# Sampling offsets read back block by block, in transfers of four partitions

**Trace summary.** The page is one execution under the profiler, slowest core; times in us unless marked ns, Lnnn a source line. Parts: engine busy times, 40 slices in busy tenths (PEclk is TensorE's granted clock), DMA queues, the critical chain, the costliest instruction groups (busy, mean ns, idle before and its releaser), DMA issues.

```text
span 790.7 us, 12062 instructions
## 1 busy us (share of the span) xinstructions
PE 692.5 (88%) x4179; PEld 376.7 (48%) x4179; DVE 464.1 (59%) x766; ACT 287.2 (36%) x519; POOL 273.9 (35%) x228
## 2 busy tenths in 40 slices
PE   8981999899998899985579999999938878999996
PEld 4441888443333433342234444333403436888884
DVE  1114999245546655549989975555476573544552
ACT  1114600025661356527640002566171123454440
POOL 4000475110001411219929961001103405666641
PEclk7995999989999999999989999999879989999999
DMA  8377300100100010002100001011000048777734
GB/s 220 89 138 160 125 1 1 54 0 22 27 20 14 0 28 20 23 10 94 49 2 0 1 28 26 20 27 44 0 0 1 0 127 282 242 236 234 240 116 85
DMA packets 41955, 55.48 MB, mean 70 GB/s; under 512 B 11376, under 2 KB 32496, under 8 KB 41904
## 3 DMA queue, kind: packets, MB, share of 16 engines
q1 hardware_dynamic: 35520, 49.62, 22.2%
q0 software_dynamic: 2496, 3.84, 1.4%
q10 hardware_dynamic: 3888, 1.36, 0.8%
HBM read 46.21 MB, written 13.31 MB: 75 GB/s over the span
## 4 chain that ended last, share of the span: by engine, by line
PE 54%; DVE 26%; issue 6%; DMA 6%; POOL 4%; ACT 2%; ACTq 1%; SPq 0%; DVEq 0%; POOLq 0%
PE psall L926 11%; PE psall L932 11%; PE psall L1161 7%; DVE ARENA L1573 6%; DVE ARENA L1605 4%; PE psall L985 4%; PE psall L1183 4%; PE psall L920 2%; POOL ARENA L662 2%; PE psall L1150 2%; DVE ARENA L1470 2%; POOL RSTD L592 2%; PE psall L885 2%; PE psall L1000 1%; PE psall L871 1%
## 5 line engine op out<-in xcount | busy, mean ns | idle before, releaser
L705 ACT ACTIVATE SQ<-psall 128x512 f32<-128x512 f32 x16 | 9.6, 597 | 191.3 <-PE psall L885 191.3
L719 ACT ACTIVATE GELT<-psall,B 128x512 f32<-128x512 f32 x96 | 58.1, 688 | 33.7 <-PE psall L926 33.6
L1378 DVE SCALAR_TENSOR_TENSOR HWTT<-psall,B,HWTT 128x512 f32<-128x512 f32 x48 | 36.0, 751 | 56.2 <-PE psall L932 55.5
L871 PE MATMUL psall<-CST 128*128 128x512 f32 x136 | 69.0, 653 | 0.0
L926 PE MATMUL psall<-Z,EW 64*128 64x512 f32 x256 | 66.0, 635 | 0.0
L1161 PE MATMUL psall<-ARENA 64*128 64x128 f32 x468 | 62.4, 280 | 2.1 <-DMA ARENA<-w_rows 1.3
L592 POOL TENSOR_TENSOR RSTD<-VEPS,NEGHALF 128x8 f32<-128x8 f32 x16 | 26.0, 1643 | 109.5 <-DVE VEPS L1237 101.0
L1681 DVE TENSOR_TENSOR ARENA<-ARENA,psall 128x512 f32<-128x512 f32 x39 | 26.8, 688 | 60.5 <-ACT ARENA L853 58.7
L1161 PEld LDWEIGHTS psall<-ARENA 64*128 64x128 f32 x468 | 55.0, 187 | 5.0 <-ACT ARENA L836 2.5
L662 POOL TENSOR_TENSOR ARENA<-ARENA 128x1024 f32<-128x1024 f32 x21 | 50.5, 2405 | 18.6 <-DVE ARENA L1605 17.2
L1605 DVE TENSOR_TENSOR ARENA<-ARENA,psall 128x1024 f32<-128x1024 f32 x48 | 54.4, 1206 | 3.8 <-ACT psall L788 3.8
(11 more groups left out here) (253 smaller groups left out, 1323.3 us busy)
## 6 DMA issues: line engine op xcount, KB each, us to landing
ARENA<-w_rows SPq DMA_DIRECT2D x39, 576.0 KB
EW<-in_experts SPq DMA_DIRECT2D x24, 128.5 KB, 2.1
w_rows<-in_swiglu SPq DMA_DIRECT2D x2, 1536.0 KB
z_rows<-ARENA SPq DMA_DIRECT2D x4, 512.0 KB, 5.4
ARENA<-v_scratch SPq DMA_DIRECT2D x32, 55.0 KB
conv_scratch<-ARENA SPq DMA_DIRECT2D x4, 432.0 KB
ARENA<-conv_scratch SPq DMA_DIRECT2D x8, 216.0 KB, 6.9
EW<-in_experts SPq DMA_DIRECT2D x24, 64.0 KB, 1.8
```

The lines of the kernel that those rows point to most:

```text
L719: act.activation(GEL[u % 8], PS[u % 4][:], ACT.Gelu, bias=B1[:, bass.ds(i * 8 + (m * 16 + (u // 8) * 2 + chunk), 1)]).then_inc(S["gelu_don ...
L871: nc.tensor.matmul(PS[bank][:], IDENT, CST[:, 0:BLK], start=True, stop=True, skip_group_check=True)
```

**Old kernel.**

| | before |
|---|---|
| median of 3 runs | 789.57 us (786.25 to 791.89) |
| the profiled execution, its own time | 792.51 us |
| span of the profiled execution | 790.7 us |
| PE busy | 692.5 us (88%) |
| DVE busy | 464.1 us (59%) |
| ACT busy | 287.2 us (36%) |
| POOL busy | 273.9 us (35%) |
| all DMA packets | 41955, 55.48 MB |

**Computes.**

```python
def _L0_conv_ref(input_features, Wq, Wk, Wv, off_w, off_b, attn_w, attn_b, Wo):
    v = jnp.einsum('oc,nchw->nohw', Wv, x)
    offsets = _conv2d(x, off_w, off_b)                  # 8 x (8*9*2) x 16 x 16
    aw = jax.nn.sigmoid(_conv2d(x, attn_w, attn_b))     # 8 x (8*9) x 16 x 16
    off = offsets.reshape(N, HEADS, K2, 2, Ho, Wo_sp)
    gx = gx_base[None, None, None, None, :] + off[:, :, :, 0] * (2.0 / W)
    gy = gy_base[None, None, None, :, None] + off[:, :, :, 1] * (2.0 / H)
    ...                                                 # floor, four corners, weights
    sampled = corner(y0, x0, wy0 * wx0) + corner(y0, x1, wy0 * wx1) + corner(y1, x0, wy1 * wx0) + corner(y1, x1, wy1 * wx1)
    head_out = jnp.einsum('nhckxy,nhkxy->nhcxy', sampled, awr)
    return jnp.einsum('oc,nchw->nohw', Wo, combined)

x = x + _L0_conv_ref(_ln_c(x), ...)
...                                                     # experts 0, mixer 1, experts 1, mixer 2, experts 2, mixer 3, experts 3
```

**Modification.** The input's second half is loaded by ScalarE's queue, ahead of the constants. Each block of the convolution result is stored half by half and read back once its two stores have landed, in loads of four partitions (32 loads where there were 8). The packing of the weights waits until all loads of `OFF` have landed. TensorE runs three warm-up matmuls where it ran two. `BLK` is 512, `NB` and `HALVES` are 2, `HEADS` is 8, `HPIX` is 128, `RAW_PER_HEAD` is 27 and `CCH` is 108.

```diff
+        N_OFF = HEADS * HALVES * NB
...
             xv = d["x"].rearrange("(h n) c p -> h c n p", h=HALVES)
-            for hf in range(HALVES):
-                sp.dma_start(half(X, hf).rearrange("c (n p) -> c n p", p=PIX), xv[hf]).then_inc(S["x_loaded"], 16)
+            sp.dma_start(half(X, 0).rearrange("c (n p) -> c n p", p=PIX), xv[0]).then_inc(S["x_loaded"], 16)
             sp.dma_start(CW[:], d["conv_w"]).then_inc(S["conv_w_loaded"], 16)
...
             for ch in range(2):
                 for b in range(NB):
-                    sp.wait_ge(S["co_done"], 4 * ch + 2 * (b + 1))
-                    sp.dma_start(conv_d[ch * CCH:(ch + 1) * CCH, :].rearrange("c (h x) -> c h x", h=HALVES)[:, :, b * BLK:(b + 1) * BLK],
-                                 CO[:, ch, :].rearrange("c (h x) -> c h x", h=HALVES)[:, :, b * BLK:(b + 1) * BLK]).then_inc(
-                                     S["co_stored"], 16)
-                sp.wait_ge(S["co_stored"], 32 * (ch + 1))
-                for h in range(ch * HEADS // 2, (ch + 1) * HEADS // 2):
-                    sp.dma_start(OFF[16 * h:16 * h + 16],
-                                 dram(conv_d, h * RAW_PER_HEAD * N_IMG * PIX,
-                                      [[HPIX, 16], [N_IMG * PIX, RAW_PER_HEAD], [1, HPIX]])).then_inc(S["off_loaded"], 16)
-
+                    for hf in range(HALVES):
+                        c0 = (hf * NB + b) * BLK
+                        sp.wait_ge(S["co_done"], 4 * ch + 2 * b + hf + 1)
+                        sp.dma_start(conv_d[ch * CCH:(ch + 1) * CCH, c0:c0 + BLK], CO[:, ch, c0:c0 + BLK]).then_inc(S["co_stored"], 16)
+                    sp.wait_ge(S["co_stored"], 32 * (2 * ch + b + 1))
+                    for h in range(ch * HEADS // 2, (ch + 1) * HEADS // 2):
+                        for hf in range(HALVES):
+                            p0 = 16 * h + 8 * hf + 4 * b
+                            sp.dma_start(OFF[p0:p0 + 4],
+                                         dram(conv_d, h * RAW_PER_HEAD * N_IMG * PIX + (hf * NB + b) * BLK,
+                                              [[HPIX, 4], [N_IMG * PIX, RAW_PER_HEAD], [1, HPIX]])).then_inc(S["off_loaded"], 16)
+
+            sp.wait_ge(S["off_loaded"], 16 * N_OFF)
             sp.wait_ge(S["far_known"], 1)
...
+            xv = d["x"].rearrange("(h n) c p -> h c n p", h=HALVES)
+            act.dma_start(half(X, 1).rearrange("c (n p) -> c n p", p=PIX), xv[1]).then_inc(S["x_loaded"], 16)
             act.dma_start(CST[:], d["cst"][:, 0:int(C_END)]).then_inc(S["const_loaded"], 16)
...
-            act.wait_ge(S["off_loaded"], 16 * HEADS)
+            act.wait_ge(S["off_loaded"], 16 * N_OFF)
...
-                    for _ in range(2):
+                    for _ in range(3):
                         nc.tensor.matmul(PS[7][:], KVQ[:, 0:P], KVQ[:, 0:BLK], start=True, stop=True, skip_group_check=True)
...
-            dve.wait_ge(S["off_loaded"], 16 * HEADS)
+            dve.wait_ge(S["off_loaded"], 16 * N_OFF)
```

**After the run.** New time over old: 1.0232, so slower.

The changed kernel takes 807.48 us in the median of four runs (805.86 to 808.87), the kernel before 789.42 us over the four runs beside it (786.25 to 791.89). The ratio is 1.0232 with an interval of 1.0185 to 1.028: slower by about 18 us. Whether that is more or less than 2% the interval leaves open.

A forecast was written before the change was run, and what follows sets the result against it. The prediction took SyncE's store, landing and load rounds as the bound: four of 14.6 us from 38.8 end at 97, OFF lands near 100, 30 us later than 69.8, less up to 1 us at the start; 818 us, range 798 to 844.

The forecast's parts named there:

- four rounds on one queue: SyncE's queue between convolution and sampling: four rounds of store, landing and loads, from 38.8 to 97 us.
- The strongest way to the other side: Stores land in 3.5 us, loads take 0.32 each: OFF near 69 us, kernel 788; within 1% 0.09, faster 0.03.
- a round bound by its issues alone: SyncE's read-back rounds: if only the issues bound a round, the kernel takes 799 us; no chance given.
- the size of a round: SyncE's read-back: 1.0 us of store issues, 4.8 until landed, 8.8 for eight loads, together 14.6 us.
- the forecast landing at 100 us: End of the OFF read-back: the tail lands at about 100 us, 30 us later than 69.8.
- 3 us of tail: End of the OFF read-back: four rounds end at 97 us and the tail lands at about 100.
- The case in which a run takes twice as long: OFF loads: 864 DMA runs a round at half the assumed rate, kernel about 845 us; no chance given.
- held by the window loads: SyncE's queue before the change: first round starts at 38.77 us, its loads only at 45.27, because window loads hold it.
- about four engines: Four-partition loads later in the kernel: DMA share 0.28 of 16 engines, read as about four engines busy.
- the loads' drain alone sets the time: OFF loads: eight loads of a round queue on the same four engines, 864 runs taking 8.8 us.
- The start was given up to 1 us: Kernel start: second input queue and third warm-up matmul may give back up to 1 us.
- the later packing costs nothing: Weight packing after the OFF loads: no visible cost, as nothing waits for it before the last stage.

**Why the prediction was right in its direction, and where its sum was off.**

The main cause of the 18 us: the block-wise read-back makes four trips of stores, landing and loads on SyncE's queue where there were two, and the stores of a block stand behind the loads of the block ahead. A trip, or round, takes 11.4 to 12.2 us with loads of four partitions, while the convolution finishes a block every 7.7 us, so the queue falls behind: the last block was ready at 49.27 us and its stores were issued at 67.87. With the stores on ScalarE's queue and the same 32 loads, the kernel took 787.08 us instead of 807.48, and the read-back values (`OFF`) had landed at 64.14 us instead of 85.82. The landing of `OFF` in the kernels that were tried; all of them have the earlier start:

| stores and waits | loads | `OFF` landed | median |
|---|---|---|---|
| on ScalarE's queue, none behind loads | 32 of 4 partitions | 64.14 us | 787.08 us |
| SyncE, two trips | 8 of 16 partitions | 64.99 us | 789.70 us |
| SyncE, four waits, loads behind two of them | 8 of 16 partitions | 67.00 us | 790.85 us |
| SyncE, two trips | 32 of 4 partitions | 74.51 us | 797.13 us |
| SyncE, two trips | 16 of 8 partitions | 74.82 us | 802.35 us |
| SyncE, four trips (the change) | 32 of 4 partitions | 85.82 us | 807.48 us |

With loads of four partitions, none, two and four trips give 64.1, 74.5 and 85.8 us, about 5.4 us a trip. With loads of 16 partitions, four waits instead of two cost 2.0 us. Neither part alone makes the change: the waits added 2.0 us, the smaller loads 9.5, both together 20.8. Four trips with larger loads between them were not tried, as a load of 16 partitions spans two blocks; so it is not shown how the 20.8 us divide between more trips and smaller loads. Of the 20.8 us the rest of the change took 4.8 back, of which 4.0 are the earlier start of the convolution; that leaves the 16.0 us between 69.83 and 85.82. The sampling began later, with TensorE at its lower clock level (0.50 in the window from 85 to 90 us; before, 0.52 from 70 to 80 us), and at its end the delay was 16.7 us (146.27 to 162.95). Between the medians it is 18.1 us, between the two profiled executions 13.3; executions of one kernel differ by up to 10 us here, so the last 2 us can't be placed.

Point by point:

- That four rounds on one queue would put the landing of `OFF` later held. The strongest way to the other side, a round of 7 us, did not come, and neither did a round bound by its issues alone (1.0, 4.8 and 3.8, together 9.6 us): rounds were 11.4 to 12.2 us.
- The term that was off is the size of a round, 14.6 us as the sum of 1.0 for the stores' issues, 4.8 until they land and 8.8 for eight loads. The 8.8 us were taken as time in which SyncE is held. It was held for 5.2 to 6.0 us, and the landing of the next stores (4.7 to 5.3 us) then ran beside the rest of the loads' drain. So the parts overlap where the sum stacked them, and `OFF` landed 16 us later, not 30, and the kernel took 18 us more, not 28. Of the 14.2 us between the forecast landing at 100 us and the measured one, 4.6 lie in the first store, issued at 34.18 instead of 38.8 us, and 9.6 in the rounds. As the time from the first issue to the landing of the last eight loads the sum was right: 8.8 and 3 us of tail, measured 11.8.
- The case in which a run takes twice as long was put at about 845 us. By the prediction's own sum it is more: a round of 23.4 us, four of them from 38.8 ending at 132 us, and so some 852 us or above.
- The prediction read the first loads' start at 45.27 us in the kernel before as held by the window loads. Those held SyncE's queue until 38.7 us only; the rest was the stores' issues and landing.
- The prediction read a DMA share of 0.28 of 16 engines as about four engines. The share is no count of engines, as 1.28 of 16 would be 20; that it goes with the partitions of a load is shown (0.31, 0.64 and 1.28 for 4, 8 and 16). That the loads' drain alone sets the time, as the prediction went on to conclude, fell: the same loads without stores between them were done by 64 us.
- The Trainium skill (DMA: Bandwidth & Descriptors, "Why a DMA increments its semaphore by 16 and not by 1") puts such a load of four partitions on the lowest-numbered four engines. The trace agrees with that in the proportion of the shares (0.31, 0.64 and 1.28 for 4, 8 and 16 partitions); which engines they are no row shows.
- The start was given up to 1 us and brought 4.3. The warm-up matmul was counted as filler, but it shortened the gap before the input: before, TensorE stood still from 5.0 to 7.2 us and then ran at the lower clock until about 18 us. With the third matmul alone it stood still from 7.05 to 8.14 us, the granted clock stayed at 1.00, and the convolution began at 18.25 us instead of 21.12.
- That the later packing costs nothing held. Its last transfer was issued by 100.5 us, and the weights were read from 664 us on. Nor did it help to take it away from the loads: the last four loads of 16 partitions took 10.29 us with it beside them and 10.46 without.
- An earlier `OFF` did not show in the time, and why is open. With the landing 4.8 us earlier the kernel was at 1.0001 of the time before (0.9962 to 1.004), with 5.7 us earlier at 1.0005 (0.9968 to 1.0042), with 3.6 us earlier at 0.9984 (0.9954 to 1.0015). The first two intervals end at a gain of 3.0 and 2.5 us and rule out the full lead; the third just allows it. The profiles disagree on where a lead goes. In the first of these kernels it is there when the sums are stored (141.53 to 146.27) and gone at the store before the last stage (633.76 to 631.97), and its granted clock between 185 and 350 us was 0.95 instead of 0.99; but that profile is of the slowest of its ten runs. In the second 2.1 us were left at that store (629.90), and in the third 6.3 (625.68).

**What to carry to other kernels.**

Where a read-back through DRAM is cut into smaller pieces, the pieces' stores should not stand behind the pieces' loads in one queue with a wait in each: give stores and loads a queue each, or count each further trip in full, 5.4 us here. The same 32 loads were done 22 us earlier once the stores went by another queue. Even so the smaller pieces gained nothing here, 1.0005 of the time before. And loads of few partitions had a small DMA share and took longer for the same bytes (16.4 us in loads of four partitions, 10.5 in loads of 16), and they kept SyncE's queue longer (11.5 to 12.5 us against 1.9).

**What the hardware showed that was not expected.**

- SyncE's issues of small loads were quick only at the start of a batch: 0.25 to 0.36 us each for the first six of four partitions, then 0.9 to 2.4 us. Eight issues took 5.2 to 6.0 us for that reason. What holds the later ones is not shown.
- How long a pair of stores took to land went with the loads ahead of it: 3.0 to 3.5 us with no load of `OFF` just ahead, 4.7 to 5.3 us behind eight loads of four partitions, about 9 us behind four loads of 16 (9.14) or eight of eight (8.97).
- Loads of four partitions started slowly after a pause and sped up: 36 to 41 GB/s in the first 5 us, 79 later, at nearly the same DMA share (0.31 to 0.33 and 0.28). In the stream without stores between them it was 82 GB/s. Why is open; eight partitions stayed at 60 GB/s, which is not explained here either.
- A single filler matmul of 1.7 us before the input landed was worth 2.9 us at the start of the convolution, though the kernel's time did not show it (0.9984, 0.9954 to 1.0015).
